# New step orders for the four compute engines of a two-layer gated cross-attention kernel

## What was changed

All four strings of `ORDER` are replaced; every engine has the same steps as before in another sequence. As the first query product can now come ahead of the first key and value product, it gets the waits for the bias rows that stood only in the latter. Of the strings, the openings are shown, and one stretch of TensorE's from the middle:

```diff
     "tensor": """
-        A.kv0 A.T0 A.kv1 A.q0 A.T1 C.r0 A.q1 A.kT0 A.qT0 A.s0 A.s1 A.kT1 A.qT1 A.T2 A.mT0 A.kv2 A.q2 A.s2 D.st0 A.s3
-        D.st1 A.T3 A.mT1 A.kT2 D.pv0 A.qT2 D.st2 A.kv3 A.s4 D.st3 D.oT0 A.q3 A.s5 D.pv1 D.aT0 A.T4 D.oT1 A.mT2 A.q4
+        A.T0 A.T1 A.q0 A.q1 A.kv0 A.kv1 C.r0 A.qT0 A.kT0 A.s0 A.qT1 A.kT1 A.s1 A.s2 A.T2 A.mT0 D.st0 A.s3 A.kv2 A.q2
+        A.mT1 D.st1 A.T3 A.kv3 D.pv0 D.st2 A.kT2 A.q3 A.qT2 D.st3 D.oT0 A.s4 D.aT0 D.pv1 A.s5 A.kT3 A.qT3 D.o0 A.mT2
...
-        A.s10 D.st9 F.u5 D.pv4 A.s11 F.u6 D.oT4 A.T6 F.d0 D.aT4 A.q6 D.o4 F.d1 A.mT5 F.T1 F.d2 A.kv6 D.st10 F.d3 F.d4
+        F.T1 D.st8 A.s10 F.d1 F.u6 D.st9 A.s11 F.d2 F.d3 D.pv4 A.mT5 A.T6 F.u7 A.q6 A.kv6 D.oT4 F.u8 F.d4 F.d5 F.d6
...
     "vector": """
-        C.w0 A.ln0 A.ln1 C.b0 C.n0 A.xn0 A.xn1 A.ln2 C.m0 A.xn2 A.kn0 C.v0 C.s0 A.ln3 A.ln4 A.qn0 C.o0 A.KT0 A.kn1
-        C.g0 W.l0 C.kl0 A.qn1 A.m0 W.l1 A.m1 A.KT1 W.l2 W.l3 A.xn3 A.ln5 A.m2 A.kn2 A.qn2 A.m3 A.xn4 A.ln6 A.KT2
+        C.w0 C.s0 A.ln0 A.ln1 A.xn0 A.xn1 C.n0 C.b0 A.ln2 C.v0 A.ln3 A.xn2 C.m0 A.kn0 A.qn0 A.ln4 C.o0 A.kn1 A.qn1
+        W.l0 W.l1 C.g0 A.KT0 C.kl0 A.m0 A.KT1 A.m1 A.m2 A.xn3 W.l2 A.m3 A.xn4 A.ln5 A.ln6 W.l3 A.kn2 A.qn2 W.l4 W.l5
...
     "scalar": """
-        C.kh0 C.g0 A.v0 A.aT0 A.ch2 A.ch3 W.h0 A.sq0 A.kh0 A.aT1 A.v1 A.qh0 A.sq1 W.h1 W.h2 A.kh1 A.QT0 W.h3 A.qh1
-        W.h4 W.h5 W.h6 W.h7 A.mT0 A.aT2 A.QT1 A.ch4 A.v2 A.sq2 D.e0 A.kh2 A.qh2 D.e1 A.mT1 A.aT3 W.h8 A.QT2 D.e2
+        C.kh0 A.aT0 C.g0 A.aT1 A.ch2 A.ch3 A.v0 A.sq0 W.h0 W.h1 A.v1 A.kh0 A.qh0 A.sq1 W.h2 W.h3 W.h4 A.QT0 A.qh1
+        A.kh1 W.h5 W.h6 W.h7 W.h8 A.QT1 W.h9 W.h10 W.h11 W.h12 W.h13 A.mT0 A.aT2 W.h14 W.h15 D.e0 W.h16 W.h17 A.v2
...
     "gpsimd": """
-        C.f0 C.r0 C.s0 A.ln0 A.ln1 A.kr0 A.ln2 A.cl2 A.cl3 A.qr0 A.kl0 A.kr1 A.ql0 A.qr1 C.p0 A.kl1 A.ql1 W.l0 W.l1
+        C.f0 C.r0 A.ln0 A.ln1 C.p0 C.s0 A.ln2 A.cl2 A.kr0 A.qr0 A.kr1 A.ql0 A.qr1 A.kl0 A.ql1 A.kl1 A.ln3 W.l0 W.l1
...
@@ -888,6 +888,8 @@
                 pe.wait_ge(S["a_aT"], n + 1)
                 if n == 0:
                     pe.wait_ge(S["wq_in"], 16)
+                    pe.wait_ge(S["ones_ready"], 7)
+                    pe.wait_ge(S["brow_ready"], 3)
                 for kc in range(KC):
                     MM(AW(n)[:, 512:768], half(aT, n)[:, kc * P:(kc + 1) * P], wq[:, kc * D:(kc + 1) * D], kc == 0, False)
                 MM(AW(n)[:, 512:768], ones2[:], brow[:, 0:D], False, True).then_inc(S["q_ps"], 1)
```

More of the change, by code:

```diff
@@ L17 @@
     "tensor": """
-        A.kv0 A.T0 A.kv1 A.q0 A.T1 C.r0 A.q1 A.kT0 A.qT0 A.s0 A.s1 A.kT1 A.qT1 A.T2 A.mT0 A.kv2 A.q2 A.s2 D.st0 A.s3
-        D.st1 A.T3 A.mT1 A.kT2 D.pv0 A.qT2 D.st2 A.kv3 A.s4 D.st3 D.oT0 A.q3 A.s5 D.pv1 D.aT0 A.T4 D.oT1 A.mT2 A.q4
-        A.kv4 D.o0 D.aT1 A.kT3 D.st4 D.o1 A.qT3 D.st5 A.qT4 D.pv2 A.s6 F.T0 D.oT2 A.s7 D.aT2 A.kT4 D.o2 A.mT3 A.s8
-        D.st6 F.u0 A.s9 D.st7 F.u1 A.mT4 A.T5 D.pv3 A.kv5 D.oT3 A.q5 D.aT3 F.u2 D.o3 F.u3 D.st8 A.qT5 A.kT5 F.u4
-        A.s10 D.st9 F.u5 D.pv4 A.s11 F.u6 D.oT4 A.T6 F.d0 D.aT4 A.q6 D.o4 F.d1 A.mT5 F.T1 F.d2 A.kv6 D.st10 F.d3 F.d4
@@ new lines @@
+        A.mT1 D.st1 A.T3 A.kv3 D.pv0 D.st2 A.kT2 A.q3 A.qT2 D.st3 D.oT0 A.s4 D.aT0 D.pv1 A.s5 A.kT3 A.qT3 D.o0 A.mT2
+        A.T4 D.oT1 A.s6 D.st4 A.q4 A.kv4 D.aT1 A.s7 D.st5 D.o1 D.pv2 A.mT3 D.oT2 A.qT4 D.aT2 A.kT4 F.T0 D.o2 A.s8
+        F.u0 A.s9 D.st6 F.u1 D.st7 A.mT4 A.T5 F.u2 A.kv5 D.pv3 A.q5 D.oT3 F.u3 D.aT3 F.d0 A.kT5 D.o3 A.qT5 F.u4 F.u5
+        F.T1 D.st8 A.s10 F.d1 F.u6 D.st9 A.s11 F.d2 F.d3 D.pv4 A.mT5 A.T6 F.u7 A.q6 A.kv6 D.oT4 F.u8 F.d4 F.d5 F.d6
+        F.d7 A.kT6 D.aT4 F.u9 D.o4 A.qT6 F.d8 D.st10 A.s12 L.T0 F.u10 F.u11 A.s13 D.st11 F.u12 D.pv5 A.mT6 A.T7 F.u13
@@ new lines @@
+        A.kv7 A.q7 D.oT5 F.u14 D.aT5 L.sc0 F.d9 A.kT7 D.o5 L.pT0 A.qT7 F.d10 L.ro0 A.s14 D.st12 F.d11 F.u15 A.s15
+        D.st13 F.T2 F.d12 D.pv6 A.mT7 F.d13 D.oT6 F.d14 F.d15 D.aT6 F.u16 D.o6 F.u17 D.st14 F.u18 F.u19 D.st15 F.u20
+        D.pv7 L.T1 F.u21 L.sc1 D.oT7 F.u22 D.aT7 F.u23 D.o7 L.pT1 F.d16 L.ro1 F.d17 F.d18 F.d19 F.d20 F.T3 R.T0 F.d21
+        F.d22 F.u24 F.d23 F.u25 F.u26 R.lg0 F.u27 F.u28 R.pT0 F.d24 F.u29 F.u30 L.T2 F.u31 F.d25 F.d26 F.d27 F.d28
+        F.d29 F.d30 F.d31 B.u0 B.u1 R.T1 L.sc2 B.u2 B.d0 R.lg1 B.d1 B.u3 R.pT1 L.pT2 B.d2 B.d3 L.ro2 B.d4 B.d5 L.T3
@@ L32 @@
+        B.d6 B.u4 L.sc3 R.T2 B.u5 B.u6 L.pT3 R.lg2 B.d7 B.u7 R.pT2 L.ro3 B.u8 B.d8 B.d9 B.d10 B.d11 R.T3 B.d12 B.u9
+        R.lg3 B.u10 B.d13 R.pT3 B.d14 B.d15 B.u11 B.d16 B.d17 B.d18 B.d19 B.u12 B.d20 B.d21 B.d22 B.d23 B.u13 B.u14
+        B.d24 B.u15 B.d25 B.d26 B.d27 B.d28 B.d29 B.d30 B.d31
     """,
     "vector": """
-        C.w0 A.ln0 A.ln1 C.b0 C.n0 A.xn0 A.xn1 A.ln2 C.m0 A.xn2 A.kn0 C.v0 C.s0 A.ln3 A.ln4 A.qn0 C.o0 A.KT0 A.kn1
-        C.g0 W.l0 C.kl0 A.qn1 A.m0 W.l1 A.m1 A.KT1 W.l2 W.l3 A.xn3 A.ln5 A.m2 A.kn2 A.qn2 A.m3 A.xn4 A.ln6 A.KT2
@@ L36 @@
[L36 to L40, removed]
@@ L41 @@
-        F.g19 L.m1 D.rn7 L.c1 F.g20 F.g21 D.x7 F.st7 R.xn0 F.g22 F.ln3 F.g23 F.xn3 L.x1 R.ln1 F.lo3 R.xn1 R.T0 F.x2
-        L.ln2 F.g24 L.xn2 F.g25 R.t0 F.g26 F.g27 F.g28 F.g29 F.g30 F.g31 R.pT0 F.x3 L.ln3 L.m2 L.xn3 R.T1 L.c2 R.t1
-        L.x2 R.pT1 R.ln2 B.x0 B.x1 R.xn2 L.m3 L.c3 R.T2 R.t2 L.x3 R.pT2 R.ln3 R.xn3 R.T3 B.x2 B.x3 R.t3 R.pT3 B.x4
+        C.w0 C.s0 A.ln0 A.ln1 A.xn0 A.xn1 C.n0 C.b0 A.ln2 C.v0 A.ln3 A.xn2 C.m0 A.kn0 A.qn0 A.ln4 C.o0 A.kn1 A.qn1
+        W.l0 W.l1 C.g0 A.KT0 C.kl0 A.m0 A.KT1 A.m1 A.m2 A.xn3 W.l2 A.m3 A.xn4 A.ln5 A.ln6 W.l3 A.kn2 A.qn2 W.l4 W.l5
@@ new lines @@
+        W.l6 W.l7 A.xn5 W.l8 A.KT2 A.ln7 A.kn3 A.qn3 D.rn0 A.m4 W.l9 A.m5 A.KT3 D.x0 D.rn1 A.m6 A.xn6 F.st0 A.m7
+        A.qn4 A.kn4 D.x1 F.st1 F.ln0 D.rn2 F.xn0 A.KT4 F.lo0 A.m8 D.x2 F.st2 A.m9 F.g0 F.g1 A.xn7 F.g2 A.kn5 D.rn3
+        A.qn5 F.g3 A.KT5 D.x3 F.st3 F.ln1 F.xn1 F.g4 F.g5 F.lo1 A.m10 F.g6 A.m11 F.g7 D.rn4 A.kn6 F.g8 A.qn6 F.x0
+        A.KT6 L.ln0 F.g9 D.x4 L.xn0 F.st4 A.m12 F.g10 F.g11 A.m13 F.g12 F.g13 D.rn5 A.kn7 A.qn7 F.g14 L.m0 A.KT7 L.c0
+        D.x5 F.st5 F.ln2 L.x0 A.m14 R.ln0 F.xn2 A.m15 F.g15 F.lo2 D.rn6 F.x1 L.ln1 F.g16 D.x6 L.xn1 F.st6 F.g17 F.g18
@@ L44 @@
+        F.g19 F.g20 F.g21 D.rn7 L.m1 L.c1 F.g22 F.g23 D.x7 F.st7 R.xn0 F.ln3 L.x1 F.xn3 R.ln1 F.lo3 R.T0 R.xn1 F.g24
+        F.x2 L.ln2 F.g25 F.g26 R.t0 F.g27 R.pT0 F.g28 L.xn2 F.g29 F.g30 F.g31 F.x3 L.ln3 L.m2 L.xn3 R.T1 L.c2 R.t1
+        R.pT1 L.x2 R.ln2 R.xn2 L.m3 R.T2 L.c3 R.t2 B.x0 B.x1 R.pT2 L.x3 R.ln3 R.xn3 R.T3 R.t3 R.pT3 B.x2 B.x3 B.x4
         B.x5 B.x6 B.x7
@@ L46 @@
     "scalar": """
-        C.kh0 C.g0 A.v0 A.aT0 A.ch2 A.ch3 W.h0 A.sq0 A.kh0 A.aT1 A.v1 A.qh0 A.sq1 W.h1 W.h2 A.kh1 A.QT0 W.h3 A.qh1
-        W.h4 W.h5 W.h6 W.h7 A.mT0 A.aT2 A.QT1 A.ch4 A.v2 A.sq2 D.e0 A.kh2 A.qh2 D.e1 A.mT1 A.aT3 W.h8 A.QT2 D.e2
-        D.po0 D.e3 A.v3 A.sq3 D.po1 A.aT4 A.kh3 A.mT2 D.ev0 A.qh3 A.ch5 A.v4 A.sq4 D.ev1 D.e4 A.qh4 D.e5 A.QT3 D.po2
-        A.kh4 A.QT4 D.ev2 A.ch6 F.hi0 W.h9 A.mT3 W.h10 D.e6 F.t0 D.e7 A.mT4 A.aT5 D.po3 F.t1 F.h0 A.v5 A.sq5 D.ev3
-        A.kh5 F.t2 F.h1 A.qh5 A.ch7 F.t3 D.e8 A.QT5 F.t4 D.e9 F.t5 D.po4 F.h2 F.h3 F.t6 A.aT6 D.ev4 F.h4 W.h11 W.h12
@@ L52 @@
[L52 to L56, removed]
@@ L57 @@
-        F.t30 F.t31 F.h30 F.h31 L.T2 B.g0 R.T1 B.g1 B.g2 L.e2 B.g3 L.pT2 L.T3 B.g4 L.e3 R.T2 B.g5 L.pT3 B.g6 B.g7
-        R.T3 B.g8 B.g9 B.g10 B.g11 B.g12 B.g13 B.g14 B.g15
+        C.kh0 A.aT0 C.g0 A.aT1 A.ch2 A.ch3 A.v0 A.sq0 W.h0 W.h1 A.v1 A.kh0 A.qh0 A.sq1 W.h2 W.h3 W.h4 A.QT0 A.qh1
+        A.kh1 W.h5 W.h6 W.h7 W.h8 A.QT1 W.h9 W.h10 W.h11 W.h12 W.h13 A.mT0 A.aT2 W.h14 W.h15 D.e0 W.h16 W.h17 A.v2
+        A.sq2 A.mT1 A.ch4 D.e1 A.aT3 A.kh2 A.qh2 A.ch5 W.h18 A.v3 D.e2 D.po0 A.sq3 A.QT2 A.kh3 D.e3 A.qh3 D.ev0 W.h19
@@ new lines @@
+        D.po1 A.QT3 A.mT2 A.aT4 D.e4 A.v4 A.sq4 D.ev1 D.e5 A.ch6 A.qh4 A.kh4 D.po2 A.mT3 A.QT4 D.ev2 F.hi0 F.t0 D.e6
+        F.t1 F.h0 D.e7 A.mT4 A.aT5 F.h1 F.t2 F.h2 A.v5 A.ch7 D.po3 A.sq5 A.kh5 F.t3 A.qh5 D.ev3 F.h3 A.QT5 F.t4 F.t5
+        F.hi1 F.h4 D.e8 F.h5 F.t6 D.e9 F.h6 D.po4 A.mT5 A.aT6 F.t7 F.h7 A.v6 A.sq6 F.t8 A.kh6 F.h8 A.qh6 D.ev4 F.t9
+        A.QT6 F.h9 D.e10 L.T0 F.t10 F.t11 F.h10 D.e11 F.h11 F.t12 D.po5 A.mT6 A.aT7 F.h12 F.t13 A.v7 A.sq7 A.kh7
+        F.t14 A.qh7 D.ev5 F.h13 L.e0 L.pT0 A.QT7 F.h14 D.e12 F.t15 D.e13 F.hi2 F.h15 D.po6 A.mT7 D.ev6 F.t16 F.h16
@@ L59 @@
+        F.t17 D.e14 F.h17 F.t18 F.t19 F.h18 D.e15 F.h19 F.t20 D.po7 L.T1 F.t21 L.e1 F.t22 D.ev7 F.t23 L.pT1 F.h20
+        F.h21 F.h22 F.h23 F.hi3 R.T0 F.t24 F.h24 F.t25 F.t26 F.h25 F.h26 F.t27 F.t28 F.h27 F.h28 F.t29 F.t30 L.T2
+        F.t31 F.h29 F.h30 F.h31 B.g0 B.g1 R.T1 L.e2 B.g2 B.g3 L.pT2 L.T3 B.g4 R.T2 L.e3 B.g5 L.pT3 B.g6 B.g7 B.g8
+        R.T3 B.g9 B.g10 B.g11 B.g12 B.g13 B.g14 B.g15
     """,
     "gpsimd": """
-        C.f0 C.r0 C.s0 A.ln0 A.ln1 A.kr0 A.ln2 A.cl2 A.cl3 A.qr0 A.kl0 A.kr1 A.ql0 A.qr1 C.p0 A.kl1 A.ql1 W.l0 W.l1
@@ L62 @@
[L62 to L66, removed]
@@ L67 @@
-        R.ln3 B.l8 B.l9 B.l10 B.l11 B.l12 B.l13 B.l14 B.l15
```

(7 more changed lines are left out.)

## The computation

```python
# x: (8, 128, 256), ctx: (8, 128, 256)
x = x + tanh(g_xattn[0]) * xattn(layernorm(x), ctx)       # A, D: 16 heads of 16, only the image part of the context
x = x + tanh(g_ffn[0]) * gated_ffn(layernorm(x))          # F: 256 -> 2 x 1024 -> 256, silu(gate) * up
x = x + tanh(g_xattn[1]) * masked_attn(layernorm(x), ctx) # L: one head, keys and values are the context itself
x = x + tanh(g_ffn[1]) * block_ffn(layernorm(x))          # R, B: top 4 of 16 blocks per token, gelu, 256 -> 1024 -> 256

def xattn(x, ctx):
    q = rms_norm(x @ q_w.T + q_b) * norm_q_w
    k = rms_norm(ctx @ k_w.T + k_b) * norm_k_w
    v = ctx @ v_w.T + v_b
    return softmax(q k^T / 4) v @ o_w.T + o_b             # per head
```

## The kernel as it stood

| | before |
|---|---|
| time, median of 3 runs | 241.59 us (240.77 to 241.60) |
| profiled execution, its own time | 240.86 us |
| span of the profiled execution | 238.9 us |
| TensorE busy | 216.2 us (90%) |
| VectorE busy | 152.8 us (64%) |
| ScalarE busy | 127.8 us (53%) |
| GpSimd busy | 112.3 us (47%) |

### One profiled run, no edit

The page is one execution under the profiler, slowest core; times in us unless marked ns, Lnnn a source line. Parts: engine busy times, 40 slices in busy tenths (PEclk is TensorE's granted clock), DMA queues, the critical chain, the costliest instruction groups (busy, mean ns, idle before and its releaser), DMA issues.

```text
span 238.9 us, 5503 instructions
## 1 busy us (share of the span) xinstructions
PE 216.2 (90%) x2118; PEld 192.9 (81%) x2118; DVE 152.8 (64%) x398; ACT 127.8 (53%) x274; POOL 112.3 (47%) x153
## 2 busy tenths in 40 slices
PE   0693586998899999999999999999999999999994
PEld 0262464786689898998898999999999999999994
DVE  3799949757976875299599557798443475732011
ACT  2268456777756668764762553424356739241530
POOL 7279937865507347662813231624325313532441
PEclk9999569999999999999999999999999999999999
DMA  6999700000000000000000000000000010001011
GB/s 167 386 408 378 292 3 1 4 0 3 3 0 3 0 4 1 3 3 0 3 0 0 3 3 3 0 3 0 3 0 0 3 44 4 0 14 33 0 47 44
DMA packets 6032, 11.13 MB, mean 47 GB/s; under 512 B 884, under 2 KB 3957, under 8 KB 6007
## 3 DMA queue, kind: packets, MB, share of 16 engines
q1 hardware_dynamic: 5568, 9.99, 11.3%
q10 hardware_dynamic: 438, 0.79, 1.3%
HBM read 9.73 MB, written 1.05 MB: 45 GB/s over the span
## 4 chain that ended last, share of the span: by engine, by line
PE 71%; DVE 13%; issue 5%; DMA 4%; POOL 3%; SPq 2%; ACT 2%; DVEq 0%; ACTq 0%; POOLq 0%
PE W L831 35%; PE GG L831 17%; PE DM L831 12%; DMA wgu_raw<-in_wgu 4%; DVE mx L650 2%; PE DM L847 1%; PE W L968 1%; DVE nm L660 1%; PE W L908 1%; PE W L974 1%; PE W L847 1%; DVE nm L658 1%; PE W L901 1%; DVE KT L644 1%; DVE lgv L798 1%
## 5 line engine op out<-in xcount | busy, mean ns | idle before, releaser
L304 POOL TENSOR_TENSOR h_lo<-hf,h_hi 128x256 fp32r<-128x256 f32 x32 | 23.5, 743 | 47.0 <-ACT h_hi L410 47.0
L831 PE MATMUL GG<-fT_hi,wgu_hi 128*128 128x256 f32 x128 | 37.8, 296 | 0.3 <-DVE hf L713 0.3
L831 PE MATMUL GG<-fT_lo,wgu_hi 128*128 128x256 f32 x128 | 36.0, 281 | 0.0
L831 PE MATMUL GG<-fT_hi,wgu_lo 128*128 128x256 f32 x128 | 35.9, 280 | 0.0
L304 POOL TENSOR_TENSOR hb_lo<-hb,hb_hi 128x512 fp32r<-128x512 f32 x16 | 20.6, 1292 | 28.5 <-ACT hb L534 28.3
L831 PEld LDWEIGHTS GG<-fT_hi,wgu_hi 128*128 128x128 f32 x128 | 24.1, 188 | 1.4 <-DVE hf L713 0.5
L831 PEld LDWEIGHTS GG<-fT_lo,wgu_hi 128*128 128x128 f32 x128 | 24.1, 189 | 0.0
L831 PEld LDWEIGHTS GG<-fT_hi,wgu_lo 128*128 128x128 f32 x128 | 24.1, 189 | 0.0
L501 ACT ACTIVATE hf<-GG 128x256 f32<-128x256 f32 x32 | 12.2, 385 | 20.7 <-PE GG L831 20.5
L711 DVE SCALAR_TENSOR_TENSOR hf<-hf,GG 128x256 f32<-128x256 f32 x32 | 13.3, 417 | 14.4 <-ACT hf L501 14.4
L831 PE MATMUL W<-bT_hi,w_hi 128*128 128x256 f32 x64 | 20.1, 315 | 0.0
(11 more groups left out here) (251 smaller groups left out, 656.5 us busy)
## 6 DMA issues: line engine op xcount, KB each, us to landing
wgu_raw<-in_wgu SPq DMA_DIRECT2D x4, 512.0 KB, 11.0
w_raw<-in_w SPq DMA_DIRECT2D x4, 512.0 KB, 9.3
wd_raw<-in_wd SPq DMA_DIRECT2D x2, 512.0 KB, 12.2
cs<-in_ctx SPq DMA_DIRECT2D x1, 1024.0 KB, 15.8
out_x<-xs SPq DMA_DIRECT2D x8, 128.0 KB, 1.8
xs<-in_x SPq DMA_DIRECT2D x1, 768.0 KB, 8.1
csT<-in_ctxT SPq DMA_DIRECT2D x1, 768.0 KB, 8.9
wkv_raw<-in_wkv ACTq DMA_DIRECT2D x1, 512.0 KB, 6.8
```

The source lines that it names most:

```text
L304: POOL.tensor_tensor(out, full, hi, ALU.subtract).then_inc(S[s], 1)
L831: return nc.tensor.matmul(out, a, b, start=start, stop=stop, skip_group_check=True)
```

## Measured

New time over old: 1.0297, so slower.

| | before | after |
|---|---|---|
| time, median | 241.18 us (240.71 to 241.60, 4 runs) | 249.31 us (248.54 to 249.71, 4 runs) |
| profiled execution, its own time | 240.86 us | 249.00 us |
| span of the profiled execution | 238.9 us | 247.1 us |
| TensorE busy | 216.2 us | 217.6 us |
| TensorE idle (span less busy) | 22.7 us | 29.5 us |

The change makes the kernel slower: 1.0297 times the time of before (95% interval 1.0243 to 1.0352), 8.1 us. TensorE sits idle for 6.8 us more and is busy for 1.4 us more.

What follows compares the result with a forecast made beforehand. TensorE was taken to bound the kernel over most of its span, with gains left in the first 45 us and at product kind changes. Sum: 241.6 + 4.7 - 2 - 0.7 = 243.6 us, range 238.8 to 247.0 us.

Steps and rivals of the forecast that it cites:

- The late opening: Opening: query products go first and wait for bias rows; first scores come 4 to 5 us later, adding 4.7 us.
- The idle time that was to come back: From 30 us on: weight splits made early remove about 2 us of TensorE's idle time there and later.
- Fewer changes of product kind: TensorE's order: some four to eight fewer changes of product kind save 0.5 to 1 us, summed as 0.7 us.
- a way to a faster kernel: 30 to 60 us: splits already done, TensorE's idle time vanishes and absorbs the late opening; about 239 us; faster 0.30.

## Review

### Why the prediction had the direction and not the size

The forecast was 243.6 us, in a range up to 247.0 us; the kernel took 249.31 us. It had three terms: a later start that costs, idle time that comes back, and fewer changes of product kind.

**The late opening, forecast at 4.7 us: right in mechanism, too small.** The forecast read from the timeline that the query products, now first, would wait for the bias rows until 13.0 us (measured 13.08), that the key and value product would start near 17.3 us (17.05), that the square of the query would come near 20 us (19.74), and that the first scores, the first products of query and key, would be 4 to 5 us late (5.5 us). The new opening put alone into the kernel before makes it 249.03 us, 7.5 us more. Its span grows by 4.8 us of idle time of TensorE and by 4.0 us of busy time for the same products. The granted clock, 0.87 and 1.00 before in the stretches from 30 to 45 and 45 to 60 us, is 0.61 and 0.79 there. Beyond the first products the forecast priced a late start in idle time only; in this kernel busy time at a lower clock came to nearly as much again. No run separates the clock from the rest, and in the changed kernel itself TensorE is busy for only 1.4 us more, and idle for 6.8 us more.

**The idle time that was to come back, 2 us: this step failed.** The forecast took it that splits of weights into a high and a low half, moved early, would leave VectorE and GpSimd free afterwards, so that TensorE's idle time between 30 and 60 us would shrink. "Early" was exactly those stretches. From 45 to 60 us TensorE's idle time grew from 0.8 to 3.8 us, while VectorE's work went from 10.4 to 13.9 us and GpSimd's from 9.0 to 14.5; from 30 to 45 us it shrank by 0.35 us only. With the old opening put back, VectorE has five low halves of weights ahead of the copy of a transposed key, which is ready at 43.0 us and copied from 46.4 us, and three waits for VectorE make up all 4.9 us of TensorE's idle time from 45 to 60 us. With VectorE's low halves and four of GpSimd's put late, the copy starts at 42.2 us and the kernel falls from 248.1 to 244.8 us; with the old opening and only GpSimd's four late it had stayed at 248.0 us.

The low halves, subtractions of the high half from the weight, also take longer in the new place, as GpSimd has subtractions of its own beside them. VectorE's ten of 128x512 take 10.8 us in all in the kernel after and 8.3 us in the kernel before. In the kernel after, VectorE's subtractions of 128x512, by tile (line, out<-in and count, then shortest, median and longest ns):

```profile
L693 DVE TENSOR_TENSOR w_lo<-w_raw,w_hi x4: 678/1303/1646, 45.2 to 54.6; 128x512 fp32r<-128x512 f32 x4
L693 DVE TENSOR_TENSOR fT_lo<-DM,fT_hi x4: 678/684/693, 70.1 to 162.9; 128x512 fp32r<-128x512 f32 x4
L693 DVE TENSOR_TENSOR wd_lo<-wd_raw,wd_hi x2: 678/1228/1779, 37.3 to 44.6; 128x512 fp32r<-128x512 f32 x2
```

Where one input is in PSUM (`fT_lo`, from the bank `DM`) the same form never takes over 0.70 us; where both come from SBUF it takes up to 1.78 us, and in the kernel before 0.68 us while GpSimd does nothing. The Trainium skill, page "SBUF — State Buffer", sections "Who interferes with whom" and "Summary: rules for kernel authors", says that a VectorE instruction with two SBUF inputs contends with a GpSimd instruction that reads SBUF, and that the second to issue waits until the first has finished. The trace agrees: 1.78 us is 0.68 us and most of one of GpSimd's subtractions, which take 1.27 us. So moving splits to a stretch in which both engines have subtractions bought less time later here than it cost there.

**Fewer changes of product kind, 0.7 us: not there.** The forecast counted some stretches by eye and had four to eight changes fewer. Counted over TensorE's whole string (float32, split, float16 and bfloat16 steps as kinds, a plain product with a split or bfloat16 bias product behind it as two) there are 164 before and 167 after. The first of the three products of the gate and up groups, which pays for a change of kind, takes 296 ns before and 294 ns after in the mean, which over its 128 is 0.3 us at most.

**The main cause.** Two causes make most of the loss, and they overlap. The new opening is by itself enough for it: 7.5 of 8.1 us when put alone into the kernel before. The new orders behind the opening are nearly enough as well: with the old opening put back the kernel still takes 248.06 us, 6.6 us more than the kernel before beside it, and of these 3.2 us go when the low halves that stand too early on VectorE are put late. With the low halves late and the opening new the kernel takes 248.66 us; with both undone, 244.81 us. Each alone gives back 1.25 or 0.65 us, both together 4.5 us. The first product of the first feed-forward layer shows the overlap: it begins at 64.6 us before and at 70.8 us after, at 69.9 us with the old opening, at 67.4 us with the low halves late, and at 63.9 us with both. So the old opening's lead of 5.6 us at the first scores is nearly gone by then when the low halves are early. The low halves late give back 3.4 us by then even with the new opening, but 2.6 us are lost again behind it, as the halves stand in other steps' way in their late places. The forecast named a way to a faster kernel, in which idle time further on absorbs the late opening; what happened is that one delay absorbed a part of the other.

**What stays open.** About 3 us of the loss remain with both undone (1.0126 times the time of before, 1.0067 to 1.0185). At the first product of the feed-forward layer that kernel is not late any more, so they come behind it. A part is the making of the edit: from 100 to 160 us TensorE is idle for 2.0 us there and for 0.25 us in the changed kernel, and two waits for normalised pairs that stand behind moved low halves are 0.8 and 0.6 us of it. About 2 us come behind the last down product of the first feed-forward layer, in the changed kernel as in this one; 1.35 us of them are idle time of TensorE from 200 to 220 us, and no run undid that. Whether the high halves, which ScalarE makes earlier in the new orders, cost something is not shown either: the one run that put them late, with other splits, took 252.13 us and made TensorE wait 5.8 us in one piece for another step. Two suspects are settled. A wait of 4.0 us at the transposes of the query of tile 1, which the kernel before does not have, is not what holds the kernel with both undone: with that wait gone by the old sequence of steps it took 0.24 us less. Four low halves on GpSimd that lay on the chain of waits, 5.0 us of work, are not it either: moved late alone they made the kernel 1.4 us slower, and beside the old opening they changed nothing (248.03 against 248.06 us).

### What to carry to other kernels

In a kernel of fixed step orders, a step is priced by what stands behind it in its own queue: put work that nobody needs yet behind the steps that TensorE waits for next, above all in the opening, where TensorE had little else to do here and its granted clock was 0.50 from 25 to 30 us. A delay that is undone alone and gives back little may still be a full cause, since a second one can hide behind it, or since the undoing costs something elsewhere; undo both, put each alone into the kernel before, and compare the begin of the same product in the middle of the traces and not the end alone. Subtractions from SBUF on VectorE and GpSimd side by side ran nearly one after the other here (up to 1.78 us on VectorE instead of 0.68 us), so a forecast should price two such queues as one.

### What the runs showed of the hardware that was not expected

A tiny operation can be stretched as much as a large one. In the kernel after, two small operations of the routing, `lgv` of 128x16 and `rep` of 128x4, take 0.24 and 0.22 us for the first tile of the pair and 1.28 and 1.30 us for the second, as soon as GpSimd begins two subtractions; TensorE waits 1.26 us for the result, most of the new idle time between 200 and 220 us. In both kernels these operations take 0.22 to 0.24 us wherever GpSimd is idle beside them. In the kernel before, one `lgv` took 1.07 us beside a subtraction of GpSimd, and TensorE waited 0.2 us for what follows from it. VectorE, then GpSimd, in the kernel after:

```profile
207.64 0.24 DVE L798 TENSOR_SCALAR lgv<-lg,t 128x16 f32<-128x16 f32 x1
207.79 0.22 DVE L800 TENSOR_SCALAR rep<-t 128x4 f32<-128x4 f32 x1
207.92 1.28 DVE L798 TENSOR_SCALAR lgv<-lg,t 128x16 f32<-128x16 f32 x1
209.11 1.30 DVE L800 TENSOR_SCALAR rep<-t 128x4 f32<-128x4 f32 x1
...
207.84 2.55 POOL L304 TENSOR_TENSOR hb_lo<-hb,hb_hi 128x512 fp32r<-128x512 f32 x2 [4.18 <-ACT hb L534]
```
